# Another order of the first loads, of the gates of batch 0 and of the stores in a two-matmul residual kernel

### What does this kernel compute?

```python
# x: (8, 256, 1024) f32
w = weight[adapter_ids]                                  # (8, 1024, 1024)
x = x + einsum('bij,bkj->bik', x, w)                     # stage 1
base   = einsum('btd,od->bto', x, W)                     # stage 2
logits = einsum('btd,ed->bte', x, Wr) + 5.0 * one_hot(language_ids, 8)[:, None, :]
topw, topi = top_k(logits, 2)
gates  = sum(one_hot(topi, 8) * softmax(topw)[..., None], axis=-2)
h      = einsum('btd,erd->bter', x, A)
lora   = einsum('bter,bte,eor->bto', h, gates, B)
x = x + base + 2.0 * lora
```

### What was edited?

x of batch 0 is issued as four transfers by ScalarE's queue, where the fourth was issued by SyncE's. The third half row of the adapter is loaded, cast and subtracted whole, where it was done in two halves with semaphores of their own. In stage 2 of batch 0 both gates are worked out one behind the other, ahead of the split of B, and the two transposes stand elsewhere in TensorE's order. The four stores of a batch are issued behind the last half row of the next stage 1, where they stood between its half rows. The diff, without the lines that only drop names or change counts:

```diff
@@ -316,12 +312,7 @@
             for i in range(2):
                 at = slice(i * HK // 2, (i + 1) * HK // 2)
                 sp.dma_start(a_raw[:, 0, 1, at], w_adapt[a_id, 0, :, at]).then_inc(first_in[i], 16)
-            load_a(0, a_id, 1)
-            load_first_x(sp, XP - 1)
-            for i in range(2):
-                at = slice(i * HK // 2, (i + 1) * HK // 2)
-                sp.dma_start(a_raw[:, 2, 1, at], w_adapt[a_id, 1, :, at]).then_inc(third_in[i], 16)
-            for m in range(3, 2 * OT):
+            for m in range(1, 2 * OT):
                 load_a(0, a_id, m)
             sp.dma_start(lang_sb[:], lang_ids).then_inc(lang_in, 16)
             for k in range(K):
@@ -336,9 +327,10 @@
             for b in range(1, NB):
                 for m in range(RING, 2 * OT):
                     load_a(b, a_id, m)
-                    at = m - RING
-                    if at in (0, 2, 4, 6):
-                        store(b - 1, at // 4, at // 2 % 2)
+
+                for t in range(NT):
+                    for part in range(2):
+                        store(b - 1, t, part)
                 if b + 1 < NB:
                     a_id = a_next
                     for m in range(RING):
@@ -399,14 +391,9 @@
                     act.wait_ge(early_in[m - RING], 16)
                 else:
                     g = ring(b, m)
-                    act.wait_ge(a_in[g % RING], 16 * (g // RING + (0 if g % RING in (0, 2) else 1)))
+                    act.wait_ge(a_in[g % RING], 16 * (g // RING + (0 if g % RING == 0 else 1)))
                 nc.scalar.copy(half_row(b, m, a_hl, early_hl)[:, 0, :],
                                half_row(b, m, a_raw, early_raw)[:, 1, :]).then_inc(a_high, 1)
-
-            def high_third(i):
-                act.wait_ge(third_in[i], 16)
-                at = slice(i * HK // 2, (i + 1) * HK // 2)
-                nc.scalar.copy(a_hl[:, 2, 0, at], a_raw[:, 2, 1, at]).then_inc(third_high, 1)
 
             def high_y(b, o):
                 act.wait_ge(y_sum, b * OT + o + 1)
@@ -506,10 +493,10 @@
                 for k in range(KC):
                     high_t(T3, k)
                 high_a(1, RING - 1)
-                weight_of_second(0, 0)
-                high_hgT(0, 0)
-                weight_of_second(0, 1)
-                high_hgT(0, 1)
+                for t in range(NT):
+                    weight_of_second(0, t)
+                for t in range(NT):
+                    high_hgT(0, t)
                 for piece in PIECES[0]:
                     plain_result(0, piece)
 
@@ -552,13 +539,11 @@
                 if more:
                     high_x(b + 1, S4)
 
-            for i in range(XP - 1):
+            for i in range(XP):
                 load_first_x(act, i)
             for i in range(XP):
                 high_x(0, i)
-            for i in range(2):
-                high_third(i)
-            for m in range(ASIS + 1, RING + 3):
+            for m in range(ASIS, RING + 3):
                 high_a(0, m)
             for b in range(NB):
                 stage1(b)
@@ -579,14 +564,9 @@
                 low(x_hl[:, ks, 1, :], x_raw[:, ks, :], x_hl[:, ks, 0, :]).then_inc(x_split, 1)
 
             def low_a(b, m):
-                dve.wait_ge(a_high, b * 2 * OT + m - ASIS)
+                dve.wait_ge(a_high, b * 2 * OT + m + 1 - ASIS)
                 hl = half_row(b, m, a_hl, early_hl)
                 low(hl[:, 1, :], half_row(b, m, a_raw, early_raw)[:, 1, :], hl[:, 0, :]).then_inc(a_split, 1)
-
-            def low_third(i):
-                dve.wait_ge(third_high, i + 1)
-                at = slice(i * HK // 2, (i + 1) * HK // 2)
-                low(a_hl[:, 2, 1, at], a_raw[:, 2, 1, at], a_hl[:, 2, 0, at]).then_inc(third_split, 1)
 
             def sum_y(b, o):
                 dve.wait_ge(half_done, b * 2 * OT + 2 * o + 2)
@@ -816,11 +796,11 @@
                 low_b22(3)
                 low_x(1, 0)
                 gates(0, 0)
+                gates(0, 1)
                 low_b()
                 low_hgT(0, 0)
-                gates(0, 1)
+                low_hgT(0, 1)
                 low_x(1, 1)
-                low_hgT(0, 1)
                 low_a(1, 0)
                 low_a(1, 1)
                 low_x(1, 2)
@@ -861,12 +841,9 @@
                     finish(b, piece)
 
             nc.vector.memset(out_sb[:, 0, 0:TOK], 0.0).then_inc(zeros_set, 1)
-            for i in range(XP - 1):
+            for i in range(XP):
                 low_x(0, i)
-            for i in range(2):
-                low_third(i)
-            low_x(0, XP - 1)
-            for m in range(ASIS + 1, RING + 2):
+            for m in range(ASIS, RING + 2):
                 low_a(0, m)
             for b in range(NB):
                 stage1(b)
@@ -899,11 +876,8 @@
                             if k % KC == KC - 1:
                                 last.then_inc(half_done, 1)
                             continue
-                        if b == 0 and m == ASIS:
-                            if k % 2 == 0:
-                                pe.wait_ge(third_split, k // 2 + 1)
-                        elif k % KC == 0:
-                            pe.wait_ge(a_split, b * 2 * OT + m - ASIS)
+                        if k % KC == 0:
+                            pe.wait_ge(a_split, b * 2 * OT + m + 1 - ASIS)
                         if o == (1 if b == 0 else 0) and k % (K // XP) == 0:
                             pe.wait_ge(x_split, b * XP + k // (K // XP) + 1)
                         ko = slice(k % KC * P, (k % KC + 1) * P)
@@ -975,11 +949,11 @@
                 for k in range(KC, K):
                     pe.wait_ge(b22_split, k - KC + 1)
                     plain(k, y_hl[:, A22], (CD,), (1,), False, k == K - 1)
-                    if k == KC + 1:
+                    if k == K - 2:
                         turn(0, 0)
                 for k in range(KC, K):
                     plain(k, y_hl[:, A12], (CX,), (1,), False, k == K - 1)
-                    if k == KC + 1:
+                    if k == KC:
                         turn(0, 1)
                     elif k == K - 2:
                         lora(0, 0, (0, 1))
```

More of the change, by code:

```diff
@@ L134, in build @@
         first_in = [sem(f"first_in{i}") for i in range(2)]
-        third_in = [sem(f"third_in{i}") for i in range(2)]
-        third_high = sem("third_high")
-        third_split = sem("third_split")
         early_in = [sem(f"early_in{i}") for i in range(2 * OT - RING)]
```

### Where does the old version spend its time?

One profiled execution on the slowest core, in us unless ns is written; L12 is line 12 of the kernel. 1 busy time (PEld: TensorE's weight loads), 2 busy tenths in 40 slices (PEclk: granted clock), 3 DMA queues, 4 the chain that ended last, 5 costly groups with the idle time before them and its releaser, 6 DMA issues.

```text
span 402.8 us, 7431 instructions
## 1 busy us (share of the span) xinstructions
PE 397.1 (99%) x2734; PEld 374.8 (93%) x2734; DVE 292.0 (72%) x738; ACT 179.9 (45%) x382; POOL 8.2 (2%) x17
## 2 busy tenths in 40 slices
PE   8999999999999999999999999999999999999997
PEld 4999999999988999889998999989998899988996
DVE  2979994899868875678756787587865877658733
ACT  4867623756425362343614355152632535334420
POOL 0042000000000000000000000000000000000000
DMA  6998005633057230762218530284305733064002
GB/s 216 390 380 295 30 2 162 229 133 107 0 180 244 102 105 2 254 214 86 74 37 280 194 113 8 94 270 158 107 0 160 251 114 106 2 225 141 2 0 106
DMA packets 32148, 56.10 MB, mean 139 GB/s; under 512 B 3696, under 2 KB 8944, under 8 KB 32112
## 3 DMA queue, kind: packets, MB, share of 16 engines
q1 hardware_dynamic: 31680, 54.84, 40.1%
q10 hardware_dynamic: 432, 0.79, 0.6%
HBM read 47.22 MB, written 8.39 MB: 138 GB/s over the span
## 4 chain that ended last, share of the span: by engine, by line
PE 84%; DVE 6%; DMA 3%; SPq 3%; issue 2%; ACT 1%; POOL 0%; DVEq 0%; ACTq 0%; POOLq 0%
PE ps L992 39%; PE ps L916 22%; PE ps L918 12%; PE ps L948 6%; DVE w_hl L574 2%; DMA w_raw<-w_res 2%; SPq L290 1%; DMA a_raw<-w_adapt 1%; PE ps L913 1%; PE ps L928 1%; PE ps L914 1%; DVE w_raw L640 1%; DVE w_raw L659 1%; DVE w_raw L647 1%; PE ps L935 0%
## 5 line engine op out<-in xcount | busy, mean ns | idle before, releaser
L916 PE MATMUL ps<-x_hl,a_hl 128*128 128x512 f32 x384 | 133.4, 393 | 0.0
L918 PE MATMUL ps<-x_hl,a_hl 128*128 128x256 f32 x464 | 129.0, 278 | 0.0
L574 DVE TENSOR_TENSOR a_hl<-a_raw,a_hl 128x512 fp32r<-128x512 f32 (+1 forms) x117 | 77.8, 682 | 24.6 <-ACT a_hl L403 21.1
L992 PE MATMUL ps<-w_hl,s_hl 128*128 128x290 f32 x672 | 93.5, 297 | 0.0
L992 PEld LDWEIGHTS ps<-w_hl,s_hl 128*128 128x128 f32 x672 | 91.2, 189 | 0.0
L918 PEld LDWEIGHTS ps<-x_hl,a_hl 128*128 128x128 f32 x464 | 87.4, 188 | 0.0
L916 PEld LDWEIGHTS ps<-x_hl,a_hl 128*128 128x128 f32 x384 | 72.0, 188 | 16.5
L403 ACT CAST a_hl<-a_raw 128x512 fp32r<-128x512 f32 x115 | 68.6, 619 | 18.2 <-DMA a_raw<-w_adapt 17.8
L992 PE MATMUL ps<-w_hl,y_hl 128*128 128x290 f32 x504 | 70.7, 298 | 0.0
L992 PEld LDWEIGHTS ps<-w_hl,y_hl 128*128 128x128 f32 x504 | 68.3, 189 | 0.3
L457 ACT COPY out_sb<-ps 128x290 f32<-128x290 f32 x56 | 22.5, 402 | 47.5 <-PE ps L992 47.5
(11 more groups left out here) (75 smaller groups left out, 379.2 us busy)
## 6 DMA issues: line engine op xcount, KB each, us to landing
a_raw<-w_adapt SPq DMA_DIRECT2D x116, 256.0 KB, 3.3
x_raw<-xT SPq DMA_DIRECT2D x29, 256.0 KB, 3.9
out<-out_sb SPq DMA_DIRECT2D x14, 384.0 KB, 3.8
early_raw<-w_adapt SPq DMA_DIRECT2D x10, 256.0 KB, 5.9
w_raw<-w_res SPq DMA_DIRECT2D x8, 290.0 KB, 6.3
out<-out_sb SPq DMA_DIRECT2D x16, 128.0 KB, 3.3
w_raw<-w_res SPq DMA_DIRECT2D x8, 162.0 KB, 6.0
w_raw<-w_res SPq DMA_DIRECT2D x8, 128.0 KB, 7.2
```

Of the source, the lines that this page charges most:

```text
L574: return nc.vector.tensor_tensor(to, raw, high.bitcast(F32), ALU.subtract)
L916: nc.tensor.matmul(bank, a_h, x_hl[:, k, :, :].rearrange("p h n -> p (h n)"), start=(k == 0), stop=False)
L918: last = nc.tensor.matmul(bank[:, 0:TOK], a_l, x_hl[:, k, 0, :], start=False, stop=(k == K - 1))
L992: last = nc.tensor.matmul(ps[:, bank + run, 0:Q], y[:, yl, k, :], w_hl[op][:, k, h, run * Q:(run + 1) * Q], start=(start and k == 0 and i ...
```

### How fast was the old version?

| what | before |
|---|---|
| time, median of 3 runs | 404.14 us (403.93 to 404.9) |
| profiled execution: its time, its span | 404.59 us, 402.8 us |
| TensorE busy with matmuls | 397.1 us (99%) |
| VectorE busy | 292.0 us (72%) |
| ScalarE busy | 179.9 us (45%) |
| DMA, mean over the span | 139 GB/s |
| TensorE waiting for VectorE's split adapter rows | 0.8 us, 3 times |
| SyncE waiting to load a half row (ring full) | 187.2 us, 104 times |

### What happened to the run time?

About level: a run takes 0.42% less time than it did.

The changed kernel takes 402.43 us (median; 402.18 to 402.94, 6 runs), the kernel before 404.12 us (403.76 to 404.9, 6 runs). The ratio is 0.9958, 95% interval 0.9944 to 0.9973: faster by 0.42%, or 1.7 us, about twice the 0.84 us that was forecast.

A forecast was written before the change was run, and what follows sets the result against it. The prediction took TensorE to bound the kernel, busy for 397.1 of 402.8 us. Its terms summed as 404.14 - 0.4 - 0.47 = 403.3 us, range 402.5 to 404.4 us.

The forecast's parts named there:

- The start, put at nothing: Start of batch 0: third half row within 0.3 us of its old time, later 0.43 us wait absorbs it; term 0.
- The gates, -0.4: End of batch 0: first transpose six matmuls later, so its 0.40 us wait for the gates goes; -0.4 us.
- The stores, -0.47: Stage 1 of batch 1: stores behind the loads remove two half-row waits, 0.27 and 0.20 us; -0.47 us.
- The strongest way to slower: Start: x's fourth quarter delays first half row, third row over 1 us late, second gates late; 405.4 us; slower, chance 0.10.

### Why was the prediction right in direction and half the size?

The cause of the measured 1.7 us: TensorE no longer waits in stage 2 of batch 0 (0.75 us), nor for two late half rows in stage 1 of batch 1 (0.95 us). The 0.75 us are the wait before the first transpose, 0.61 us from start to start, and about 0.13 us behind a split weight near 49.4 us. The transpose and the two half rows were named in the prediction, and both terms were sized too low, 0.40 for 0.61 us and 0.47 for 0.95 us; the weight was not named. The two profiled executions differ by 1.65 us, 404.59 and 402.94 us, the medians by 1.69.

**The size of a wait, missed.** The prediction took the idle time shown before a matmul as what the wait costs: 0.40 us at the transpose, 0.27 and 0.20 us in stage 1. But matmuls overlap, each shown 0.28 us long and started every 0.12 us, and the row counts as idle only what is left behind the shown end of the one before. From start to start the two waits of stage 1 cost 0.53 and 0.44 us, and with the stores alone moved, that stage went from 23.98 to 23.03 us and the kernel's median from 404.42 to 403.49 us. At the transpose 0.61 us were lost where 0.40 was shown. This error is some 0.7 us of the 0.87 us by which the forecast of 403.3 us was too high; most of the rest is the start.

**The start, put at nothing: the part that the prediction had wrong in its mechanism.** The third half row was to be taken up within 0.3 us of where it was. It came 0.78 us later: with the fourth quarter of x ahead of it the first half row took 5.3 us to land instead of 3.3, and TensorE stood idle for 1.20 us. The wait for a weight at 33.90 us took that up, as was said, because it too was worth more than its shown 0.43 us: TensorE was 0.71 us behind when stage 2 began (31.58 against 30.87 us) and 0.03 us behind at 34.8 us. The prediction also said that this wait hides a gain. In no trace with the new start does it: the weight itself comes earlier. In the execution with the new start and the gates left as they were, TensorE could begin at 7.37 instead of 7.95 us, did not wait there either, and was 0.55 us ahead of the kernel before behind that place (34.24 against 34.79 us). Further on, the transfers had moved 0.30 MB more by 12 us, the weights landed 0.6 to 0.8 us earlier, and VectorE began the first gates 0.74 us earlier. With the start alone changed, the wait at the transpose was gone, with the gates in their old order, and so was the one near 49.4 us: from 44.5 us to stage 1 of batch 1 took 16.27 us instead of 16.97.

**The gates, -0.4: right in mechanism.** The transpose at its later place has no wait. The second one, for which no wait was forecast, has a short one with the old start, 0.33 us long where 0.27 is usual. So the gates alone give 0.50 us in that stretch (16.47 instead of 16.97). But the new start removes the same wait, so the two don't add: both together give 0.75 us, the start alone 0.70. Leaving the gates as they were cost nothing in the median (402.45 against 402.43 us), and leaving the start as it was nothing that the ratio shows (0.9957 against 0.9958, though the medians, 402.91 and 402.43 us, differ).

**The stores, -0.47: right place, half the size, and more than one trace shows.** With the stores between the half rows, stage 1 of batch 1 took 23.03, 23.42, 23.98 and 24.65 us in the profiled executions of four kernels, and 23.02 or 23.03 us in all four with the stores behind. The times agree: kernels with the stores behind spread over 0.5 to 0.8 us, those with the stores between the half rows over 1.2 to 4.7. In one execution batch 2 lost 0.45 us too and in another 0.12, against the statement that no later batch waits. Behind the last half row the stores go out from 75.86 to 77.51 us, and nothing waits for them. Of the changed kernel's three parts this is the one that it can't do without: with the stores put back alone the kernel took 404.28 us (402.41 to 407.06 in ten runs), a ratio of 0.9991 (0.9971 to 1.0010) to the kernel before. The stores between the half rows cost more with the new start than with the old one: moving them behind gave 1.6 and 1.9 us with it and 0.9 and 0.7 us without it. Three of the ten executions with the stores put back have a lowered mean clock; the other seven have a median of 404.09 us, so the clock is 0.2 us of the 1.9. Why the rest is more than with the old start isn't explained. Not settled either is by what a store delays the loads behind it, its place ahead of them in one queue or its share of the transfer engines. The Trainium skill, "DMA: Bandwidth & Descriptors", section "Issuing engines are not separate DMA queues", says that transfers of all issuing engines run on the same 16 engines and interleave, which fits either; no run here moved the stores to another queue.

**The strongest way to slower** began as written, a first half row delayed by x, and one execution of the kernel with the new start and the old stores shows it whole: 2.15 us idle, the clock at 1.2 GHz, which the prediction did not have, and stage 1 of batch 1 begun 2.15 us later than in the changed kernel. Two more executions of that kernel have a mean clock of 0.996; the other 29 with the new start, the changed kernel's six among them, have 0.999 or 1.000. The changed kernel has the same start, so it isn't shown to be free of this: a ratio of 3 in 32 leaves room for none in six.

### What carries over to other kernels?

Size a wait of TensorE by the starts of the matmuls around it, less their usual spacing; the idle time in the row is too small by the overlap, and a wait shorter than that shows no idle time at all (here 0.13 us near 49.4 us). Where loads refill a ring just in time, keep other transfers out of the stretch, and judge it by several executions: one trace may show none of the waits that the median pays. Look at the mean clock of every execution too, not only of the profiled one. Before adding two gains, ask whether both remove the same wait; here an earlier operand and a later use did, and either removed most of it.

### What did the runs show of the hardware?

- Adding one transfer of 256 KB ahead of the first operand put TensorE's first real matmul at 7.95, 7.83, 7.37 and 8.42 us in four profiled executions, where it was at 6.48, 6.39, 7.12 and 6.39 us without it. So that stretch varies by 0.7 to 1 us between kernels whose start is the same.
- After 2.15 us of idling behind the warm-up matmuls the granted clock was at 0.50 for some 3 us and the 16 plain matmuls took 5.40 us; after 1.20, 1.29 and 1.38 us of idling it stayed at 1.00 and they took 3.72 us. Each is one execution. The Trainium skill, "TensorE: Matmul & The Clock Gate", section "What's actually happening", gives 1.2 and 2.4 GHz as the idle and the busy level; the trace agrees with a factor of two in the clock.
- The transfer engines could move more at the start than in the kernel before: 240 GB/s there from 7 to 10 us, against 376 GB/s with the last quarter of x issued by the other queue and the third half row in one piece. Which of the two did it was not told apart.
